# An FFN kernel behind gathered mixing weights: the first half of x loaded in two parts, one of them after the first gather is sent

**Profile.** One profiled execution on the slowest core, in us unless ns is written; L12 is line 12 of the kernel. 1 busy time (PEld: TensorE's weight loads), 2 busy tenths in 40 slices (PEclk: granted clock), 3 DMA queues, 4 the chain that ended last, 5 costly groups with the idle time before them and its releaser, 6 DMA issues.

```text
span 77.0 us, 1205 instructions
## 1 busy us (share of the span) xinstructions
PE 72.5 (94%) x466; PEld 58.1 (75%) x466; DVE 61.9 (80%) x92; ACT 41.6 (54%) x62; POOL 8.1 (11%) x17
## 2 busy tenths in 40 slices
PE   5958999999999999999999999999999999999970
PEld 2317788878888888888888888888888888888860
DVE  0008835949999999899999979999999999996380
ACT  6122708399741763898997589698380401730000
POOL 3560000000000040000804000006100000000000
PEclk9999999999999999999999999999999999999999
DMA  0835978998660007700399990003994000002434
GB/s 1 246 129 167 315 262 260 315 406 213 238 243 17 0 0 140 132 0 0 68 202 202 181 168 9 4 0 68 204 185 87 0 0 0 0 0 92 181 136 136
DMA packets 4565, 9.64 MB, mean 125 GB/s; under 512 B 560, under 2 KB 2864, under 8 KB 4304
## 3 DMA queue, kind: packets, MB, share of 16 engines
q1 hardware_dynamic: 3488, 6.16, 23.4%
q0 software_dynamic: 928, 3.28, 22.3%
q10 hardware_dynamic: 144, 0.13, 0.5%
HBM read 5.38 MB, written 1.05 MB: 83 GB/s over the span
## 4 chain that ended last, share of the span: by engine, by line
PE 89%; DMA 6%; DVE 1%; issue 1%
PE banks L597 53%; PE banks L643 28%; PE banks L612 4%; DMA h<-in_table,rows_sb 4%; PE banks L582 2%; DMA cond_sb<-in_cond 2%; PE banks L562 1%; DVE gate_raw L466 1%; DVE h L375 1%; DVE rows_sb L471 0%
## 5 line engine op out<-in xcount | busy, mean ns | idle before, releaser
L597 PE MATMUL banks<-y_hl,up_hl 128*128 128x512 f32 x96 | 24.2, 389 | 0.0
L643 PE MATMUL banks<-h_hl,down_hl 128*128 128x512 f32 (+1 forms) x102 | 22.0, 376 | 0.0
L597 PE MATMUL banks<-y_hl,gate_hl 128*128 128x512 f32 x84 | 21.4, 391 | 0.0
L643 PEld LDWEIGHTS banks<-h_hl,down_hl 128*128 128x128 f32 x102 | 18.5, 188 | 3.6
L597 PEld LDWEIGHTS banks<-y_hl,up_hl 128*128 128x128 f32 x96 | 18.0, 188 | 3.8
L597 PEld LDWEIGHTS banks<-y_hl,gate_hl 128*128 128x128 f32 x84 | 15.7, 188 | 3.3
L269 ACT ACTIVATE silu<-banks 128x512 f32<-128x512 f32 x16 | 9.4, 594 | 7.2 <-PE banks L597 6.8
L415 DVE TENSOR_TENSOR h<-banks,silu 128x512 f32<-128x512 f32 x12 | 8.1, 683 | 0.8 <-ACT silu L269 0.8
L290 ACT ACTIVATE h_hl<-h 128x1024 fp32r<-128x1024 f32 (+1 forms) x8 | 6.7, 842 | 3.9 <-DVE h L451 3.9
L451 DVE SCALAR_TENSOR_TENSOR h<-count,h 128x512 f32<-128x512 bf16 x12 | 7.9, 683 | 0.1
L276 ACT ACTIVATE x_sb<-h 128x512 f32<-128x512 f32 x8 | 4.9, 627 | 1.7 <-DVE h L415 1.7
(11 more groups left out here) (39 smaller groups left out, 61.4 us busy)
## 6 DMA issues: line engine op xcount, KB each, us to landing
h_hl<-h POOLq DMA_DIRECT2D x4, 512.0 KB, 5.8
x_sb<-in_x SPq DMA_DIRECT2D x2, 512.0 KB, 4.2
up_raw<-in_w_up SPq DMA_DIRECT2D x4, 256.0 KB, 4.8
down_raw<-in_w_down SPq DMA_DIRECT2D x1, 1024.0 KB, 7.3
gate_raw<-in_x_t SPq DMA_DIRECT2D x1, 1024.0 KB, 6.6
down_hl<-down_raw POOLq DMA_DIRECT2D x2, 512.0 KB, 4.8
gate_raw<-in_w_gate SPq DMA_DIRECT2D x3, 256.0 KB, 4.6
out<-gate_raw SPq DMA_DIRECT2D x3, 256.0 KB, 2.3
```

What stands on the lines that cost most here:

```text
L597: last = nc.tensor.matmul(dst, w_hl[w][:, s, q, k, j], y_hl[:, m, half, k], start=i == 0, stop=i == len(terms) - 1)
L643: last = nc.tensor.matmul(bank[:, begin:end], down_hl[:, s, q, j, k * P:(k + 1) * P], h_hl[:, u, m, j, begin:end], start=(q, j, m, s) == f ...
```

**Timings so far.**

| | us |
|---|---|
| median of 3 runs | 78.23 |
| profiled execution: its own time | 78.32 |
| profiled execution: span | 77.0 |
| TensorE busy in the span | 72.5 (94%) |
| VectorE busy | 61.9 (80%) |
| ScalarE busy | 41.6 (54%) |
| chain that ended last, TensorE's share | 89% |
| the same, DMA's share | 6% |

**Reference program.**

```python
y = einsum('bct,bcd->bdt', x, table[cond])        # x (32, 32, 256), table (200, 32, 32)
h = silu(y @ w_gate) * (y @ w_up)                  # w_gate, w_up (256, 1024)
h = keep, in every 4 neighbours of h, the 2 with the largest |h|
out = x + h @ w_down                               # w_down (1024, 256)
```

**Change tried.** x's first half goes to the chip in two transfers, one for each half of T (256 KB each), from an array in which each is contiguous; both gate pieces (128 KB each) are issued right behind the first of them. The second transfer and all later loads wait until GpSimd has sent the first gather, instead of until its rows have landed. ScalarE rounds both gate pieces before it takes up y, and x lies in SBUF by half, half of T, group and column.

```diff
-        x_sb = sb("x_sb", [P, NG, T], f32)
+        x_sb = sb("x_sb", [P, NH, KT, GH, P], f32)
...
-            sp.dma_start(x_sb[:, 0:GH, :], x[0]).then_inc(x_in[0], 16)
-            sp.dma_start(raw_w[0][:, 0, 0, 0:2 * P], w_gate[0, 0, 0]).then_inc(first_in[0], 16)
-
-            sp.wait_ge(mix_in[0], 16)
+            sp.dma_start(x_sb[:, 0, 0], x[0, 0]).then_inc(x_first[0], 16)
+            for k in range(KT):
+                sp.dma_start(raw_w[0][:, 0, k, 0:2 * P], w_gate[0, 0, k]).then_inc(first_in[k], 16)
+
+            sp.wait_ge(gather_sent, 1)
             for k in range(1, KT):
-                sp.dma_start(raw_w[0][:, 0, k, 0:2 * P], w_gate[0, 0, k]).then_inc(first_in[k], 16)
+                sp.dma_start(x_sb[:, 0, k], x[0, k]).then_inc(x_first[k], 16)
             sp.dma_start(raw_w[1][:, 0, :, 0:2 * P], w_up[0, 0].rearrange("k p n -> p k n")).then_inc(up_in, 16)
...
             sp.wait_ge(up_in, 16)
-            sp.dma_start(x_sb[:, GH:NG, :], x[1]).then_inc(x_in[1], 16)
+            sp.dma_start(x_sb[:, 1], x[1].rearrange("k p i t -> p k i t")).then_inc(x_second, 16)
...
-            high_weights(0)
-            high_y(*Y_PIECES[0])
-            high_y(*Y_PIECES[1])
-            for i in range(1, LATER):
+            for k in range(KT):
+                high_weights(k)
+            for k in range(KT):
+                high_y(*Y_PIECES[k])
+            for i in range(KT, LATER):
                 high_weights(i)
...
             def mixing_by_batch():
-                pe.wait_ge(x_in[0], 16)
+                pe.wait_ge(x_first[0], 16)
...
             def mixing_by_pairs(half, first=0):
-                pe.wait_ge(x_in[half], 16)
+                pe.wait_ge(x_first[first] if half == 0 else x_second, 16)
```

More of the change, by code:

```diff
@@ L21, in adaln_ffn @@
     ACT = mybir.ActivationFunctionType
-    P = 128
     i32 = mybir.dt.int32
-    _, _, GH, T = x.shape
-    NH = 2
+    NH, KT, P, GH, _ = x.shape
+    T = KT * P
     NG = NH * GH
@@ L31, in adaln_ffn @@
     B = NB * NG
-    KT = T // P
     TH = B * D // NH
@@ L70, in adaln_ffn @@
         a_even = sb("a_even", [P, M, TH], f32)
-        a = [a_even[:], x_sb.rearrange("p g t -> p (g t)").rearrange("p (j t) -> p j t", j=M)]
+        a = [a_even[:], x_sb.rearrange("p f k i t -> p (f k i t)").rearrange("p (j t) -> p j t", j=M)]
         xt_sb = raw_w[0].rearrange("p q k n -> p (q k n)").rearrange("p (k t) -> p k t", k=KT)
@@ L107, in adaln_ffn @@
         cond_in = sem("cond_in")
-        x_in = [sem(f"x_in{i}") for i in range(NH)]
+        x_first = [sem(f"x_first{k}") for k in range(KT)]
+        x_second = sem("x_second")
         up_in = sem("up_in")
@@ L561, in mixing_by_batch @@
                             rows = slice(b * C, (b + 1) * C)
-                            last = nc.tensor.matmul(banks[cols, b, g * D:(g + 1) * D], x_sb[rows, g, cols],
+                            last = nc.tensor.matmul(banks[cols, b, g * D:(g + 1) * D], x_sb[rows, 0, 0, g, cols],
                                                     mix_w[rows, g, 0], start=True, stop=True)
@@ L582, in mixing_by_pairs @@
                                 last = nc.tensor.matmul(
-                                    y_banks[t, r, cols], x_sb[rows, g, k * P + strip * R:k * P + (strip + 1) * R],
+                                    y_banks[t, r, cols], x_sb[rows, half, k, i, t],
                                     mix_diag[rows, g].rearrange("p b d -> p (b d)"),
@@ L702 @@
     sent = {
-        "x": x.reshape(NH, B // NB // NH, NB, C, T).transpose(0, 2, 3, 1, 4).reshape(NH, P, B // NB // NH, T),
+        "x": x.reshape(NH, B // NB // NH, NB, C, T // P, P).transpose(0, 4, 2, 3, 1, 5).reshape(NH, T // P, P, -1, P),
         "x_t": x.reshape(B * C, T // P, P).transpose(2, 1, 0),
```

**Outcome.**

| | before | after |
|---|---|---|
| median, us (12 runs each) | 78.26 | 78.66 |
| lowest and highest | 78.20, 78.48 | 78.18, 79.00 |
| profiled execution, its own time | 78.32 | 78.30 |
| its span | 77.0 | 77.0 |

What follows compares the result with a forecast made beforehand. TensorE was taken to set the time, busy almost without a gap from 6.14 us, once the first gather's rows land. Sum: 78.23 - 0.1 - 0.1 + 0.05, about 78.1 us, range 77.75 to 78.45.

Steps and rivals of the forecast that it cites:

- the gather's landing: First gather's rows, landing at 5.61 us before TensorE starts: less queued ahead (512 KB, not 640), expected gain 0.1 us.
- the strongest way to slower: Late send, x's piece landing at 7.2 and crossing the gather: TensorE loses 0.3 us in mixing, 0.2 before; 78.6 us.
- The first gate products: Twelve products just after TensorE's start, 3.01 us with up to 0.29 us of gaps: expected gain 0.1 us.
- The new wait for x's second part: Part issued about 4.1 us, needed at 6.92, landing at 6.7 to 7.0, just in time: expected loss 0.05 us.
- The later pieces: Up and later pieces come about a microsecond earlier, but TensorE was not waiting for them: no gain.

**Why the prediction was wrong.**

Forecast was a small gain, 78.1 us (77.75 to 78.45); measured were 78.66 us, a loss of 0.4 in the medians (ratio 1.0034, 1.0020 to 1.0048).

**The main cause.** The second part of x's first half, 256 KB issued when the gather is sent, moves through the DMA engines from about 5 us on, just when the gather's last packets do. In most executions, to go by their times, the gathered rows then land about half a microsecond later, and all of TensorE's work hangs on them. With that one transfer at the send, and all other loads waiting for the landing as before, the kernel took 78.80 us; in an execution of 78.83 us the gather took 3.3 us instead of 2.75 and TensorE started 0.58 us later, with the rest of its chain unchanged. The new order ahead of the gather is not what costs: this kernel has it too, and its five short runs, 78.23 to 78.44 us, are as short as before. The counter-test started from a kernel that issues both parts of x's first half before the gather and the second gate piece at the send (78.45 us): another 256 KB load, needed by nobody before 16 us, was issued there first at the send, and it took 78.89. What was not seen is a profile of the changed kernel itself in one of its longer executions; both that were taken were of executions without loss (78.30 and 78.20 us). So for the changed kernel itself the cause is carried over from these two neighbours, and that TensorE sometimes waits there for x's second part as well is not excluded.

**The step that failed: the gather's landing, forecast 0.1 us earlier.** The forecast counted the bytes ahead of the gather (512 KB instead of 640) and took it that the engines had mostly drained, from a share of 59% in what it called the last microsecond before the landing. (That row is of 4 to 5 us and has the gather's own packets in it; the landing is at 5.61.) That what lies ahead is worth little was right: in the profiles without loss the gather took 2.7 us instead of 2.75. But it counted only what lies ahead. The change also puts bytes beside the gather: the DMA engines' share in microsecond 5 to 6 went from 0.02 to 0.79. The forecast named this crossing only as the strongest way to slower, at 0.2 us and together with another stall of 0.3 in the mixing. By the times it is the usual case (nine of twelve runs lie above every run of before), and in the one such execution profiled, with this transfer alone at the send, it cost 0.5 us by itself, with no stall in the mixing. That the total of this way, 78.6 us, comes close to the measured 78.66 is luck: it took 0.3 us from the mixing, where none was lost, and 0.2 from the gather, where 0.5 was.

**The first gate products, forecast 0.1 us shorter.** They took 2.95 and 2.98 us in the two profiles of the changed kernel, instead of 3.01. Half of that or more may not be the change's: 2.98 us was also measured in two kernels in which ScalarE kept the old order of its work. The weight load waits 0.15 us for VectorE's low part of the second gate piece, which kept its place behind both y pieces.

**The new wait for x's second part, forecast 0.05 us lost.** In the profiles it costs 0.02 us at most. In the first the part lands 2.8 us after its issue at 4.19, at 7.0 us, with the mixing by pairs starting at 7.00: the forecast of 6.7 to 7.0, just in time, was right. And when the gather is late, TensorE comes later as well: in the execution of 78.83 us the part landed at 6.8 us and the mixing by pairs began at 7.50.

**The later pieces, forecast to be worth nothing.** Right: the up piece was taken up 0.6 us earlier, and from 10.64 us on the chains of before and after have the same lengths.

**What to carry to other kernels.**

When the whole kernel hangs on one small gather, look at what moves beside it, and not only at what is queued ahead of it. A wait for its landing that seems to waste issue time may be what keeps the DMA engines free for its last packets. And where runs of one kernel fall into two clusters, look at the time of the profiled execution before reading its trace: here it was twice one without the loss.

**What the runs showed of the hardware.**

- Loads of another queue can stretch a gather of 64 KB: it took 2.75 us with the engines free at its end, 3.3 us with a 256 KB load issued at its send, 3.8 us with a 256 KB load and weights behind it, and 5.8 us with loads queued throughout. Each is of one execution.
- What hung late was small: in the execution with 3.3 us the gather's data had passed by 5.2 us, and its last small packet came at 5.8 to 6.0 us, where it came at 5.2 to 5.4 in the kernel before.
- What crosses matters. With 128 KB in 1 KB rows first at the send the median was that with the wait for the landing (78.45 us against 78.44); with 256 KB in 2 KB rows ahead of it, it was 0.44 us longer. Whether it is the bytes, the length of the rows or the order was not separated.
- The same crossing costs time in some executions and none in others: with x's second part alone at the send, five runs took 78.23 to 78.44 us and six 78.80 to 78.96, with nothing between.
